# Row scores issued in pairs, layer-norm statistics shared with GpSimd, job places redrawn

## The diff under test

The second row score of a slot is issued right behind the first, ahead of the jobs at half slots. The aggregation of the norm statistics leaves VectorE: GpSimd makes mean and variance from the two halves of `bn_stats` in eight small operations ahead of the power. The application on VectorE takes the negated mean. The places of jobs, reads, norms and splits are redrawn, the lead of the row maxima is 15 slots in place of 14, the filler matmuls at slots 31 and 0 are dropped (`FILL`), and in phase 0 the DMA of the maxima of group 1 is issued ahead of the load of group 0.

```diff
--- before.py
+++ after.py
@@ -52,24 +52,24 @@
 FORM_A, FORM_B, KEY_A, KEY_B = 0, 1, 1, 0
 
 
-PRE = ((7.5, "xT", 0), (9, "q", 0), (15, "k", 0))
-NEXT = ((6.5, "v", 0), (25.5, "maxT", 4))
-ATT = ((2, "maxT", 1), (10, "maxT", 2), (13, "oT", 0), (18.5, "oT", 1), (19.5, "maxT", 3), (26.5, "oT", 2))
-POST = ((0.5, "oT", 3), (1.5, "aT", 0), (5, "y", 0), (14, "x1T", 0), (16, "gate", 0), (17, "gate", 1),
-        (20, "up", 0), (21, "gate", 2), (22, "up", 1), (23, "up", 2), (24.5, "down", 0), (27, "down", 1),
+PRE = ((8, "xT", 0), (11, "q", 0), (15, "k", 0))
+NEXT = ((7, "v", 0), (26, "maxT", 4))
+ATT = ((4, "maxT", 1), (9, "maxT", 2), (13, "oT", 0), (18.5, "oT", 1), (20, "maxT", 3), (25.5, "oT", 2))
+POST = ((0.5, "oT", 3), (1, "aT", 0), (5, "y", 0), (14, "x1T", 0), (16, "gate", 0), (17, "gate", 1),
+        (19.5, "up", 0), (21, "gate", 2), (22.5, "up", 1), (23.5, "up", 2), (24.5, "down", 0), (27, "down", 1),
         (29, "down", 2), (29.5, "down", 3))
 
-READ = {"oT": 1.25, "gate": 0.25, "up": 1, "maxT": 1, "down": 2}
-X_SUMS, X_MOMENTS, X_APPLY = 1, 2.25, 2
-Y_SUMS, Y_MOMENTS, Y_APPLY, RESIDUAL = 6.5, 7.25, 8, 8
-X1_SUMS, X1_MOMENTS, X1_APPLY = 12, 13, 13
-F_MOMENTS, F_APPLY, FINAL = 31.5, 31, 31
-PARTS = ((10, "form", 0), (13, "first", 0), (16, "rest", 0), (17, "form", 1), (18, "first", 1), (19, "rest", 1),
-         (21, "second", 0), (22, "second", 1), (26, "third", 0), (29, "third", 1))
-LEAD = 14
+READ = {"oT": 1.25, "gate": 0.5, "up": 1.5, "maxT": 1, "down": 2}
+X_SUMS, X_APPLY = 4.25, 10
+Y_SUMS, Y_APPLY, RESIDUAL = 7.0, 10, 12
+X1_SUMS, X1_APPLY = 12.0, 12
+F_APPLY, FINAL = 31, 31
+PARTS = ((14, "form", 0), (15, "form", 1), (16, "first", 0), (18, "rest", 0), (19, "first", 1), (20, "rest", 1),
+         (23, "second", 0), (27, "third", 0), (30, "second", 1), (31, "third", 1))
+LEAD = 15
 MAX_TILES = 2
 WARM = {"v": 6, "xT": 3, "q": 3, "k": 0}
-FILL = {31: 2, 0: 2}
+FILL = {}
 
 
 def runs(p):
@@ -176,7 +176,7 @@
         neg_max = sb("neg_max", [HG * T, MAX_PARTS, P], BF16)
         den = sb("den", [P, T, HG])
         stats = [sb(f"stats{i}", [P, T, 6]) for i in range(4)]
-        moments = [sb(f"moments{i}", [P, T, 2]) for i in range(4)]
+        spread = [sb(f"spread{i}", [P, 3, T]) for i in range(4)]
         rstd = [sb(f"rstd{i}", [P, T]) for i in range(4)]
         neg_mean = [sb(f"neg_mean{i}", [P, T]) for i in range(4)]
 
@@ -228,7 +228,8 @@
         root_ready = [sem(f"root_ready_{n}") for n in ("x", "y", "x1", "f")]
         normed = [sem(f"normed_{n}") for n in ("x", "y", "x1", "f")]
         tanh_ready, product_ready, silu_ready = sem("tanh_ready"), sem("product_ready"), sem("silu_ready")
-        ln_step = [sem(f"ln_step_{n}") for n in ("x", "y", "x1", "f")]
+        spread_step = [sem(f"spread_step_{n}") for n in ("x", "y", "x1", "f")]
+        sums_ready = [sem(f"sums_ready_{n}") for n in ("x", "y", "x1", "f")]
         x1_ready = sem("x1_ready")
         out_ready = sem("out_ready")
 
@@ -355,12 +356,14 @@
                 return
             if pre and p > 0:
                 x_load(j)
+            if p == 0:
+                maxima_in(1)
             if load:
                 wait(sp, shifted, SLOTS * p)
                 for half in range(2):
                     wait(sp, spilled[half], 16 * DMAS_OUT * (p + 2))
                 group_in(0)
-            if att:
+            if att and p > 0:
                 maxima_in(1)
             if load:
                 group_in(1)
@@ -558,10 +561,10 @@
             if att:
                 scores(0)
             row_scores(0, 0)
+            row_scores(0, 1)
             for n in range(SLOTS):
 
                 fill(n - .25)
-                row_scores(n, 1)
                 fill(n)
                 if att:
                     shift(n)
@@ -580,6 +583,7 @@
                     turn_weights()
                 if n + 1 < SLOTS:
                     row_scores(n + 1, 0)
+                    row_scores(n + 1, 1)
                 for kind, i in jobs_of(p, n + .5):
                     job(kind, i)
                     if p == -2:
@@ -705,27 +709,16 @@
                 for t in tiles:
                     ins = nc.vector.bn_stats(stats[which][:, t, :], src[:, t, :])
                 if t == T - 1:
-                    ins.then_inc(ln_step[which], 1)
+                    ins.then_inc(sums_ready[which], 1)
 
             def norm_apply(src, dst, which, b, tiles=range(T)):
 
                 dve.wait_ge(root_ready[which], b + 1)
                 for t in tiles:
-                    ins = nc.vector.tensor_scalar(dst[:, t, :], src[:, t, :], moments[which][:, t, 0:1],
-                                                  rstd[which][:, t:t + 1], ALU.subtract, ALU.mult)
+                    ins = nc.vector.tensor_scalar(dst[:, t, :], src[:, t, :], neg_mean[which][:, t:t + 1],
+                                                  rstd[which][:, t:t + 1], ALU.add, ALU.mult)
                     if t % 2:
                         ins.then_inc(normed[which], 1)
-
-            def norm_moments(which, b):
-
-                step, st, mo = ln_step[which], stats[which], moments[which]
-                wait(dve, step, 3 * b + 1)
-                for t in range(T):
-                    ins = nc.vector.bn_aggr(mo[:, t, :], st[:, t, :])
-                ins.then_inc(step, 1)
-                dve.wait_ge(step, 3 * b + 2)
-                nc.vector.tensor_scalar(neg_mean[which][:], mo[:, :, 0], -1.0, None, ALU.mult)
-                nc.vector.tensor_scalar(rstd[which][:], mo[:, :, 1], EPS, None, ALU.add).then_inc(step, 1)
 
             def fix(n):
 
@@ -799,20 +792,12 @@
                 if pre and at == X_SUMS:
                     dve.wait_ge(x_loaded, 16 * (j + 1))
                     norm_sums(x_in, 0)
-                if pre and at == X_MOMENTS:
-                    norm_moments(0, j)
                 if post and at == Y_SUMS:
                     dve.wait_ge(job_read, job_number(p, "y"))
                     norm_sums(yn, 1)
-                if post and at == Y_MOMENTS:
-                    norm_moments(1, p - 1)
                 if post and at == X1_SUMS:
                     dve.wait_ge(x1_ready, p)
                     norm_sums(x1, 2)
-                if post and at == X1_MOMENTS:
-                    norm_moments(2, p - 1)
-                if post and at == F_MOMENTS:
-                    norm_moments(3, p - 1)
 
             if p == -1:
                 dve.wait_ge(w_loaded, 16 * 4)
@@ -869,7 +854,23 @@
 
             def inverse_root(which, b):
 
-                pool.wait_ge(ln_step[which], 3 * b + 3)
+                st, step, done = stats[which], spread_step[which], 7 * b
+                total, gap, squares = (spread[which][:, i, :] for i in range(3))
+                pool.wait_ge(sums_ready[which], b + 1)
+                nc.gpsimd.tensor_tensor(gap, st[:, :, 1], st[:, :, 4], ALU.subtract).then_inc(step, 1)
+                nc.gpsimd.tensor_tensor(total, st[:, :, 1], st[:, :, 4], ALU.add).then_inc(step, 1)
+                nc.gpsimd.tensor_tensor(squares, st[:, :, 2], st[:, :, 5], ALU.add).then_inc(step, 1)
+                pool.wait_ge(step, done + 1)
+                nc.gpsimd.tensor_scalar(gap, gap, 0.5, None, ALU.mult).then_inc(step, 1)
+                pool.wait_ge(step, done + 2)
+                nc.gpsimd.tensor_scalar(neg_mean[which][:], total, -0.5, None, ALU.mult)
+                pool.wait_ge(step, done + 3)
+                nc.gpsimd.tensor_scalar(squares, squares, 1.0 / D, EPS, ALU.mult, ALU.add).then_inc(step, 1)
+                pool.wait_ge(step, done + 4)
+                nc.gpsimd.tensor_tensor(gap, gap, gap, ALU.mult).then_inc(step, 1)
+                pool.wait_ge(step, done + 6)
+                nc.gpsimd.tensor_tensor(rstd[which][:], gap, squares, ALU.add).then_inc(step, 1)
+                pool.wait_ge(step, done + 7)
                 nc.gpsimd.tensor_tensor(rstd[which][:], rstd[which][:], minus_half[:], ALU.pow).then_inc(root_ready[which], 1)
                 wait(pool, root_ready[which], b + 1)
```

## The computation

```python
def attn(x, W_q, W_k, W_v, W_o, W_down_kv, W_up_k, W_up_v):   # 16 heads of 8
    q, k, v = x @ W_q, x @ W_k, x @ W_v
    latent = (k + v) @ W_down_kv
    k_rec, v_rec = heads(latent @ W_up_k), heads(latent @ W_up_v)
    scores = einsum('bhqd,bhkd->bhqk', heads(q), k_rec) / sqrt(128)
    scores = scores * exp(-0.01 * abs(t[:, None] - t[None, :]))
    return merge(einsum('bhqk,bhkd->bhqd', softmax(scores), v_rec)) @ W_o

def ffn(x, w_gate, w_up, w_down):                              # int weights / 127, hidden 384
    return (silu(x @ w_gate.T) * (x @ w_up.T)) @ w_down.T

x = x + layernorm(attn(layernorm(x)))
x = x + layernorm(ffn(layernorm(x)))                           # eps 1e-5, no scale or shift
```

## The kernel as it stood

| | us |
|---|---|
| median of 3 | 642.32 |
| profiled execution, its own time | 642.48 |
| its span in the profile | 640.3 |
| PE busy | 551.8 (86%) |
| VectorE busy | 520.0 (81%) |
| ScalarE busy | 351.9 (55%) |
| GpSimd busy | 286.1 (45%) |
| row maxima (L746), VectorE | 335.4 in 512 |
| row scores (L465), TensorE | 161.8 in 512 |

### Profiler output for the unedited kernel

How to read it: one execution, slowest core, us unless ns; L and a number is a source line. 1 busy time by engine, 2 the same in 40 slices (tenths; PEclk the granted TensorE clock), 3 DMA queues, 4 the chain that set the end, 5 groups by cost and what they waited for, 6 DMA issues and landing times.

```text
span 640.3 us, 11749 instructions
## 1 busy us (share of the span) xinstructions
PE 551.8 (86%) x4116; PEld 219.2 (34%) x4116; DVE 520.0 (81%) x1786; ACT 351.9 (55%) x440; POOL 286.1 (45%) x294
## 2 busy tenths in 40 slices
PE   4388798799998999999999999899988999899875
PEld 2122232243343333343344334333333334232343
DVE  3669589998899988988899989998889888884334
ACT  2411366565656665566556665567656655647611
POOL 5073137036744577445924674457632422314131
PEclk9665899998999999988999899999999999969978
DMA  3657734534153325334254414432523400100000
GB/s 97 203 109 193 204 86 135 143 71 100 52 166 100 76 60 193 90 68 100 84 164 103 101 57 160 110 72 60 191 69 69 100 2 3 34 3 19 1 16 16
DMA packets 54266, 58.94 MB, mean 92 GB/s; under 512 B 6592, under 2 KB 41472, under 8 KB 54208
## 3 DMA queue, kind: packets, MB, share of 16 engines
q1 hardware_dynamic: 53648, 56.36, 33.4%
q0 software_dynamic: 560, 1.84, 1.0%
HBM read 30.26 MB, written 27.26 MB: 90 GB/s over the span
## 4 chain that ended last, share of the span: by engine, by line
PE 58%; DVE 26%; issue 3%; ACT 3%; SPq 3%; DMA 1%; POOL 1%; DVEq 0%; POOLq 0%
PE o_acc L476 17%; DVE max_junk L746 15%; PE rowscore L465 11%; PE work L544 7%; PE work L548 4%; PE work L507 3%; PE score L451 3%; PE work L523 2%; DVE score L735 2%; PE score L436 2%; PE score L431 2%; PE work L538 2%; DVE hid L790 2%; SPq L316 1%; DVE stats L706 1%
## 5 line engine op out<-in xcount | busy, mean ns | idle before, releaser
L746 DVE CUSTOM_DVE_ANT_0 max_junk<-rowscore,fix_row 128x512 bf16<-128x512 f32 x512 | 335.4, 684 | 46.7 <-PE rowscore L465 43.6
L624 ACT ACTIVATE probs<-score 128x1024 f32<-128x1024 f32 x256 | 262.0, 1023 | 177.2 <-PE score L451 174.3
L465 PE MATMUL rowscore<-k_op,q_op 48*128 48x512 bf16 x512 | 161.8, 408 | 33.5 <-DVE row_max L746 32.3
L873 POOL TENSOR_TENSOR rstd<-rstd,minus_half 128x4 f32<-128x4 f32 x32 | 32.6, 1020 | 258.1 <-DVE rstd L728 258.1
L476 PE MATMUL o_acc<-probs,v_op 128*32 128x512 f32 x1024 | 143.4, 634 | 1.1 <-ACT probs L624 1.1
L735 DVE TENSOR_TENSOR score<-score,fix_key 128x256 f32<-128x256 f32 x256 | 108.9, 425 | 11.5 <-PE score L440 11.3
L465 PEld LDWEIGHTS rowscore<-k_op,q_op 48*128 48x128 bf16 x512 | 39.9, 93 | 198.3 <-DVE row_max L746 156.2
L451 PE MATMUL score<-q_op,shift_rows 50*128 50x128 bf16 x512 | 69.7, 228 | 1.6 <-DVE score L735 1.5
L440 PE MATMUL score<-q_op,k_op 48*128 48x128 bf16 x512 | 68.4, 223 | 0.0
L431 PE MATMUL score<-q_op,k_op 50*128 50x256 bf16 (+2 forms) x384 | 63.3, 278 | 3.5 <-DMA q_op<-neg_max 3.3
L436 PE MATMUL score<-q_op,k_op 50*128 50x256 bf16 (+2 forms) x384 | 62.5, 278 | 0.0
(11 more groups left out here) (123 smaller groups left out, 598.9 us busy)
## 6 DMA issues: line engine op xcount, KB each, us to landing
qk_rows<-parts SPq DMA_DIRECT2D x32, 384.0 KB, 3.3
q_op<-qk_rows SPq DMA_DIRECT2D x64, 192.0 KB, 3.7
k_op<-qk_rows SPq DMA_DIRECT2D x64, 192.0 KB, 4.6
qk_rows<-parts SPq DMA_DIRECT2D x32, 256.0 KB, 3.6
qk_rows<-parts SPq DMA_DIRECT2D x32, 128.0 KB, 2.8
x_in<-L_attn_x SPq DMA_DIRECT2D x8, 256.0 KB, 2.8
q_op<-neg_max SPq DMA_DIRECT2D x128, 4.0 KB
x_res<-L_attn_x SPq DMA_DIRECT2D x8, 256.0 KB, 4.8
```

Of the source, the lines that this page charges most:

```text
L465: pe.matmul(rowscore[:, e, :], q_op[batch][rows, FORM_A, h, P * qt:P * qt + P], k_op[batch][rows, KEY_A, h, :], start=True, stop=True).the ...
L624: nc.scalar.activation(probs[:, n % 4], score[:, n % 2], ACT.Exp, scale=SCORE_SCALE).then_inc(exp_done, 1)
L746: nc.vector.tensor_tensor_reduce(out=max_junk[:, e, :], in0=rowscore[:, e, :], in1=fix_row[:, first:first + S], scale=1.0, scalar=-3.0e38, ...
```

## Expected

It took TensorE and VectorE, both nearly full and taking turns, to bound the steady stages, neither being the only bound. The sum was 642.3 - 14 + 2 + 3 = 633.3 us; it predicted 633 us, range 624 to 643.

## Measured

New time over old: 0.9743, so faster.

The kernel after the change takes 624.88 us (median of 4 runs, 624.52 to 626.28) against 642.17 us before; the ratio is 0.9743, 95% interval [0.9715, 0.9771]. It is 2.6% faster, 17.3 us where 9.3 us were forecast.

The account below looks back on a forecast made before the run.

Parts of the forecast that it names:

- 12 were forecast for them: Steady stages: 2.0 us saved in each of seven, 14 us, with 2 us taken off for new stalls.
- Half of the freed time shortens the loop: Steady stages: neither engine is the only bound, so about half of both savings counts, 1.4 + 0.6 = 2.0 us each.
- 2.8 us of statistics: VectorE, each full stage: aggregations and two small operations that leave, 22.6 us over 32 norms, about 2.8 us a stage.
- 1.2 us of filler matmuls: TensorE, work bank: the dropped filler matmuls, 8.5 us in seven stages, are 1.2 us of each.
- The pairs change little: Row scores: the second already followed the first except at about ten places of a stage, so pairing changes little.
- 2 us lost to new stalls: Steady stages: 2 us taken off the 14 us gain for new stalls made by the redrawn places.
- 3 us for the norms at the end: Last stage: GpSimd operations, 1.5 us or more against 0.74 on VectorE, add about 1 us for each of three norms.
- The forecast's case for a slower kernel: Seven stages: late normalised rows and clock drops without filler, two 1 us stalls each; 645 us; chance of slower 0.14.

## Afterwards

### Why the prediction had the side right and half the size

A stage is the time from the first exponential of one of the eight phases with attention to that of the next (stage 7 ends with the last exponential); the start lies before the first one and the end behind the last. A stage is undisturbed, or at full clock, where the granted clock stayed at 1.0.

**The main cause.** VectorE has less to do in each stage, and its idle time did not grow. A stage at full clock went from 68.6 to 66.7 us; VectorE's busy time in it went from 62.2 to 60.3 us, and its idle time stayed at 6.4 us. The largest single part is the work that left VectorE: with the norm statistics put back there and all else as after, a stage took 68.5 us. That they left does not suffice. With the old places put back and all else as after, VectorE was busy 60.4 us but idle 7.7, a stage took 68.2 us, and the whole gain was gone (641.8 us, ratio 1.0007). Moved alone, on the kernel before, the statistics left the total at 641.9 us (ratio 1.0025); the redrawn places alone made it 644.8 us; the full change, in the same job, took 622.8 us. Where the 15.9 us between the two profiles lie: the eight stages became 22.2 us shorter, where 12 were forecast for them, and the start and the end together 6.4 us longer, where 3 were forecast. Stages 1 to 6 gave 12.2 us, clock drops on both sides included. Stage 0 gave 4.1, in which a stall went, and stage 7 gave 5.9, of which 14 us had run at the lower clock before.

**Half of the freed time shortens the loop: 2.0 us a stage.** The forecast took half of 2.8 us of statistics and half of 1.2 us of filler matmuls. The sum was right (1.9 us), the way to it was not, and that it came out was luck. The rows added up to 2.8 us a stage overlap their neighbours: VectorE's busy time fell by 2.0 us, and the stage got shorter by nearly all of that. Undone one at a time in the full change, the statistics cost 1.8 us of a stage, the places 1.4, the pairs 0.8 and the filler 0.5, together 4.5 us where the whole is 1.9. So the parts don't add up. Put alone into the kernel before, the statistics gave 0.8 us and the places made a stage 0.7 us longer; pairs and filler weren't tried alone.

**The pairs change little.** This step failed. With the pairs alone undone a stage took 67.55 us in place of 66.72 and the kernel 627.7 us. The few places were counted rightly, but not what stands in them: three matmul jobs of 1.13 us each between the two row scores, and VectorE idle up to 0.68 us for the second. Together two row scores took 0.39 us, as long as one alone. The Trainium skill, "TensorE: Matmul & The Clock Gate", Part 3, says that matmuls on different row groups of the array run concurrently; the trace agrees.

**2 us lost to new stalls.** This term had the wrong sign: no stage got longer, and an old stall went, because of the DMA order in phase 0, which was left out of the sum. Before, TensorE stood 3.28 us in front of the scores of group 1. Their maxima were ready, but SyncE issues its transfers in order and first waited for a store to land, to issue the load of group 0. The stage with it (stage 0) went from 67.5 to 63.4 us, and to 61.8 us in a second profile of the full change. With the old order put into the full change the stall is 6.46 us and the kernel takes 630.9 us, 8.1 us more than the full change beside it.

**3 us for the norms at the end.** This step was right in mechanism and nearly in size. The chain of small GpSimd operations, which the forecast put at 1.5 us from no row, takes 1.80 us from the first to the power, against 0.74 us on VectorE: 1.06 us a norm. The two norms ahead of the feed-forward part made theirs 2.2 us longer and the last norm 1.1 us, together 3.4 us. The end grew by 4.2 us. The rest is where the lower clock lay: the stretch up to the output projection ran faster than before (1.8 us gained), and the transpose of x1 and the first six matmuls behind it ran at 1.2 GHz (2.7 us lost; the matmuls 5.09 in place of 2.84 us).

**The start** was left out of the sum. It has the same chain of GpSimd operations ahead of the first attention and took 60.7 us in one profile of the full change and 59.5 in another, against 58.5 us before. In all seven profiles with the statistics on GpSimd it took 59.5 to 62.0 us, in the three with them on VectorE 58.4 to 59.1. With them back on VectorE and the lead of 15 slots kept it was 58.4 us. So the longer start goes with the statistics, and the lead of one slot more does not show in it.

**The clock.** The forecast's case for a slower kernel had the clock falling at the border of the stages, because the filler matmuls are gone. No such fall came back from stage to stage, and with the filler put back alone each stage only took 0.5 us more. With the full change the clock stayed at 1.0 from 72 to 582 us in one profile and had one low stretch of 17 us in the other. The kernel before had four short ones in stages 1 to 6, of which two cost 1.5 and 1.6 us, and 14 us of stage 7 at the lower level. With only the places put back there were nine in stages 1 to 7. So the new places do two things: they take 1.4 us off an undisturbed stage, and fewer stages are disturbed (stage 3 took 71.5 us with the old places and 67.0 with the new, stage 7 63.2 and 59.1).

What stays open: which of the redrawn places spares the clock, and which keeps VectorE's idle time low. They were tried only as a whole.

### What to carry to other kernels

Price work taken off a nearly full engine by two numbers: how much its busy time falls, and whether its idle time grows. Moved alone, the statistics took 1.8 us of busy time off VectorE in a stage and added 1.0 us of idle time; with the rest of the change the idle time did not grow. When two engines take turns, price a change of order by what stands between the two halves of the turn, not by how many places it touches. Work moved to an idle engine costs its longer latency wherever the chain is bare, at the start and the end, so check that the steady gain outweighs it: alone it didn't here. Where one engine issues transfers in order, look for a small, urgent one behind one that still waits for its data.

### What the runs showed of the hardware

- Short waits of TensorE can precede a fall of the clock in the midst of dense work. In each of stages 1 to 6 of the kernel before it waited 0.69 and some 0.22 us for the maxima at the same place; in three of them the clock fell 1.4 to 5.5 us behind the first of these waits, in three it did not. At 290.9 us, in stage 3, it fell, and the weighted sums took 1.60 us; in stage 2 they took 1.07:

```profile
289.19 0.39 PE L465 MATMUL rowscore<-k_op,q_op 48*128 48x512 bf16 x1 [0.69 <-DVE row_max L746]
289.80 0.39 PE L465 MATMUL rowscore<-k_op,q_op 48*128 48x512 bf16 x1 [0.22 <-DVE row_max L746]
...
290.53 1.60 PE L476 MATMUL o_acc<-probs,v_op 128*32 128x512 f32 x8
```

```profile
219.03 0.39 PE L465 MATMUL rowscore<-k_op,q_op 48*128 48x512 bf16 x1 [0.69 <-DVE row_max L746]
219.65 0.39 PE L465 MATMUL rowscore<-k_op,q_op 48*128 48x512 bf16 x1 [0.23 <-DVE row_max L746]
...
220.37 1.07 PE L476 MATMUL o_acc<-probs,v_op 128*32 128x512 f32 x8
```

  The Trainium skill, "TensorE: Matmul & The Clock Gate", section "A second HAM failure mode: psum-queue depth-cycling", tells of a kernel in which brief idle spells between groups of matmuls let the clock swing. The trace agrees that such spells stand ahead of falls, but the wait alone doesn't decide.
- A short fall of this kind cost a stage between nothing and 1.6 us. The one at 290.9 us cost nothing: its four slots (12 to 15) took 8.62 us, as in stage 2. One at 154.4 us, in the same slots of stage 1, made them 10.11 us. In the kernel before with the statistics alone moved each of five falls cost 0.2 to 0.4 us.
- The same kernel shows other low stretches in another execution: 17 us around the start of stage 1 in one profile of the full change, none there in the second. Totals of a kernel with many of them spread by 9 us (639.65 to 649.04), while a stage of the full change at full clock took 66.71 to 66.73 us in both profiles (stage 3, 67.0 in both). Stage lengths of one profile told effects of 0.5 us apart that the totals could not.
- A GpSimd operation on 128x4 elements took 0.20 to 0.24 us, the power on the same shape 1.04 us; the aggregate on VectorE took 0.15 us each.
